# Causal attention core: values product three steps behind the scores instead of two

**Trace summary.** The page is one execution under the profiler, slowest core; times in us unless marked ns, Lnnn a source line. Parts: engine busy times, 40 slices in busy tenths (PEclk is TensorE's granted clock), DMA queues, the critical chain, the costliest instruction groups (busy, mean ns, idle before and its releaser), DMA issues. The chain is left out here.

```text
span 1226.5 us, 20053 instructions
## 1 busy us (share of the span) xinstructions
PE 1090.9 (89%) x5654; PEld 713.9 (58%) x5655; DVE 906.4 (74%) x1780; ACT 704.5 (57%) x1223; POOL 532.0 (43%) x524
## 2 busy tenths in 40 slices
PE   5989999999297899999998898999999929888598
PEld 4857777777183233333335685777777715466454
DVE  6978888887577888888843697888888755535632
ACT  4157888887243377777773415878888714324152
POOL 4337666664655133332221433666666562230200
PEclk9989999999697699999999898999999968989799
DMA  9468999864717111222000566899976470000001
GB/s 346 145 234 201 255 233 262 190 110 62 212 40 180 34 29 36 50 38 35 4 1 1 192 221 234 203 246 270 261 146 108 65 212 1 1 1 1 0 1 69
DMA packets 61655, 151.14 MB, mean 123 GB/s; under 512 B 11072, under 2 KB 15872, under 8 KB 57088
## 3 DMA queue, kind: packets, MB, share of 16 engines
q1 hardware_dynamic: 38064, 95.77, 23.8%
q0 software_dynamic: 21056, 50.07, 21.1%
q10 hardware_dynamic: 2448, 4.26, 0.9%
HBM read 104.89 MB, written 44.97 MB: 122 GB/s over the span
## 5 line engine op out<-in xcount | busy, mean ns | idle before, releaser
L830 POOL DMA_INDIRECT moe_acc_rows<-xn,moe_token_of x94 | 207.4, 2207 | 148.5 <-ACT xn L935 128.2
L990 DVE TENSOR_TENSOR moe_w_lo<-moe_raw,moe_w_hi 128x1536 fp32r<-128x1536 f32 x92 | 161.9, 1759 | 59.7 <-ACT moe_w_hi L924 57.7
L2064 ACT ACTIVATE causal_prob<-causal_sc 128x512 f32<-128x512 f32 (+3 forms) x384 | 165.6, 492 | 60.8 <-PE causal_sc L1970 58.7
L924 ACT CAST moe_w_hi<-moe_raw 128x1536 fp32r x92 | 135.7, 1475 | 76.1 <-issue 74.5
L854 PE MATMUL moe_gu<-moe_w_hi,xt_hi 128*128 128x512 f32 x282 | 150.1, 532 | 0.6 <-DVE moe_w_lo L990 0.6
L1951 PE MATMUL causal_mx<-ks,causal_qs 96*128 96x512 bf16 (+3 forms) x384 | 130.5, 353 | 11.5 <-PEq L1560 6.5
L1970 PE MATMUL causal_sc<-causal_qs,ks 99*128 99x512 bf16 (+3 forms) x384 | 120.4, 333 | 3.9 <-ACT causal_prob L2064 1.8
L854 PE MATMUL moe_gu<-moe_w_hi,xt_lo 128*128 128x512 f32 x282 | 112.2, 398 | 0.0
L854 PE MATMUL moe_gu<-moe_w_lo,xt_hi 128*128 128x512 f32 x282 | 111.3, 395 | 0.0
L1902 POOL TENSOR_SCALAR_AFFINE_SELECT causal_prob<-causal_prob 128x512 f32<-128x512 f32 x64 | 40.7, 636 | 155.6 <-ACT causal_prob L2064 155.6
L846 PE MATMUL moe_gu<-moe_raw,xn 128*128 x188 | 98.0, 603 | 3.2 <-ACT moe_w_hi L907 1.9
(11 more groups left out here) (323 smaller groups left out, 2681.9 us busy)
## 6 DMA issues: line engine op xcount, KB each, us to landing
moe_raw<-in_w_gu SPq DMA_DIRECT2D x34, 1024.0 KB
moe_raw<-in_w_down SPq DMA_DIRECT2D x34, 512.0 KB
causal_qs<-causal_parts SPq DMA_DIRECT2D x48, 128.0 KB, 3.7
moe_acc_rows<-moe_zeros SPq DMA_DIRECT2D x2, 2304.0 KB
moe_acc_rows<-x SPq DMA_DIRECT2D x18, 256.0 KB
moe_xn_rows<-xn SPq DMA_DIRECT2D x2, 2048.0 KB, 10.8
x<-moe_acc_rows SPq DMA_DIRECT2D x16, 256.0 KB, 6.6
xn<-moe_acc_rows ACTq DMA_DIRECT2D x16, 256.0 KB, 7.2
```

Source lines behind the costliest of these rows:

```text
L830: pool.indirect_dma_start(acc_rows[a], bass.IndirectOffsetOnAxis(ap=token_of[:, b - 3:b - 2].bitcast(U32), axis=0), out_rows[(b - 3) % OUT ...
L924: nc.scalar.copy(w_hi[1 - s][:, :, :], raw[:, bass.ds(at + SPLIT_AT, GU_COLS - SPLIT_AT)].rearrange("p (k n) -> p k n", k=SPLIT)).then_inc ...
L990: nc.vector.tensor_tensor(w_lo[1 - s][:, :, :], raw[:, bass.ds(at + SPLIT_AT, GU_COLS - SPLIT_AT)].rearrange("p (k n) -> p k n", k=SPLIT), ...
L2064: nc.scalar.activation(prob[u % PROBS][:, h, o:CH], sc[(u * QPK + h) % BANKS][:, o:CH], ACT.Exp, scale=SCALE).then_inc(exp_done, 1)
```

**Old kernel.**

| what | value |
|---|---|
| time, median of 3 | 1231.0 us |
| the profiled execution, its time | 1228.28 us |
| its span | 1226.5 us |
| its granted TensorE clock, mean | 0.937 |
| TensorE busy | 1090.9 us (89%) |
| VectorE busy | 906.4 us (74%) |
| ScalarE busy | 704.5 us (57%) |
| GpSimd busy | 532.0 us (43%) |
| exponentials of the causal core (L2064), 384 | 165.6 us |
| its scores (L1970), 384 | 120.4 us |
| scores for its maxima (L1951), 384 | 130.5 us |
| its values products (L1987), 768 records | 81.8 us |

**Task.**

```python
qkv = einsum('bsh,oh->bso', layernorm(x), w_qkv) + b_qkv      # 8 groups of 4 q, 1 k, 1 v
q, k = rope(q), rope(k)
scores = einsum('bqhd,bkhd->bhqk', q, repeat(k, 4)) / 16
probs = softmax(where(causal, scores, min))
ctx = einsum('bhqk,bkhd->bqhd', probs, repeat(v, 4))
x = x + ctx.reshape(B, S, 512) @ w_dense.T + b_dense
```

**Modification.** The number of probability buffers rises from 3 to 4, and the distance between the scores of a step and its values product from 2 steps to 3. The copy of `po`, its transposes and the normalisation move one step later with it, and so do the transposes and the copy of the next group's first maxima. The second maxima (u == 1 on TensorE, u == 2 on ScalarE) stay where they are.

```diff
-            PROBS = 3
+            PROBS = 4
+            LAG = PROBS - 1
...
-                                if h == 2 and u >= 2:
-                                    values(g, u - 2)
+                                if h == 2 and u >= LAG:
+                                    values(g, u - LAG)
                                 elif h == 2 and not first:
-                                    values(g - 1, NS - 2 + u)
+                                    values(g - 1, NS - LAG + u)
...
-                            if u == 3 and not first:
+                            if u == LAG + 1 and not first:
                                 pe.wait_ge(neg_read, g * NCH + 2)
                                 turn_output(g - 1, 1)
-                            if u == C0 + 1 and more:
+                            if u == C0 + 2 and more:
                                 pe.wait_ge(ctx_done, g * NCH + 1)
                                 turn_maxima(g + 1, 0)
-                            if u == C0 + 4:
+                            if u == C0 + LAG + 2:
...
-                    values(KV - 1, NS - 2)
-                    values(KV - 1, NS - 1)
+                    for u in range(NS - LAG, NS):
+                        values(KV - 1, u)
...
-                            if some(g * NS + u - 1):
-                                act.wait_ge(pv_done, g * NS + u - 1)
+                            if some(g * NS + u - PROBS + 2):
+                                act.wait_ge(pv_done, g * NS + u - PROBS + 2)
...
-                            if u == 1 and not first:
+                            if u == LAG - 1 and not first:
                                 read_output(g - 1, 1)
-                            if u == C0 + 1:
+                            if u == C0 + LAG - 1:
                                 read_output(g, 0)
-                            if u == C0 + 2 and more:
+                            if u == C0 + LAG and more:
                                 read_maxima(g + 1, 0)
...
-                            if u == 4 and not first:
+                            if u == LAG + 2 and not first:
                                 normalise(g - 1, 1)
-                            if u == C0 + 5:
+                            if u == C0 + LAG + 3:
                                 normalise(g, 0)
```

**Effect.** Run time went up by 0.69%.

The kernel became slower: 1237.63 us against 1229.52 us, medians of 6 runs each (1234.2 to 1239.93 and 1227.8 to 1231.83). The ratio is 1.0069, with a 95% interval of 1.0055 to 1.0084, some 8 us.

What follows compares the result with a forecast made beforehand. No engine in the causal core has much room, TensorE being busiest; up to 0.8 us gain minus 0.5 us per head nets 0.2 to 0.3, about 2 us over seven or eight heads, less 0.5 us: 1229.5 us, range 1222 to 1236.

Steps and rivals of the forecast that it cites:

- No work disappears, and waits for probabilities or buffers are not the limit: Causal core: values hardly wait for probabilities or exponentials for free buffers, so the fourth buffer alone should give nearly nothing.
- The first four steps of a head gain up to 0.8 us, because their products have fewer columns and the transposes leave them: Steps 0 to 3: products lose 0.22 us and output transposes of 0.6 us leave; gain up to 0.8 us per head.
- The two waits of VectorE in those steps: First four steps of a head: VectorE waits for maxima matmuls, 0.55 and 0.58 us, just where the work was to shrink.
- The last four steps gain the same 0.22 us of product: Last four steps of a head: 0.22 us more product work, part of the 0.5 us per head taken back.
- The transposes were booked as 0.6 us that leaves step 3 for step 4: Output transposes, 0.6 us of TensorE work, move from step 3 to step 4, part of the first steps' gain.
- The copy of the output takes up to 0.58 us back, and is the strongest way to end slower, 1236 us: Steps 3 and 7: product stands 0.58 us behind the output copy, starving VectorE; 0.6 us times eight heads, about 1236 us.
- Three products instead of two behind the last scores cost 0.5 us: End of the core: three values products remain behind the last scores, costing some 0.5 us once.

**Why the prediction was wrong.**

It forecast 1229.5 us, 0.2 to 0.3 us less per head. Measured were 1237.63 us, and 1.06 us more per head, 31.44 against 30.38 us.

The main cause of the slowdown: one step more of distance leaves TensorE's work the same, but puts it into other steps, out of places where it filled waits and into places where it adds to them. Two parts of the change do this, and each was run without the other. With only the column counts of the values products moved by one step (and the key blocks not added up), a head took 31.05 us, 0.67 us more (ratio 1.0041, 1.0024 to 1.0058). With only the output transposes, their normalisation and the turning and reading of the next head's first maxima one step later, it took 30.88 us, 0.50 us more (ratio 1.0066, 1.0042 to 1.0091). The whole core took 4.3 and 4.4 us more in these two, against 8.3 us for the full change. Each alone lengthened steps 8 to 11 by 0.59 to 0.62 us, both together by 0.82 us; they overlap, so they are no sum.

Point by point:

- *No work disappears, and waits for probabilities or buffers are not the limit.* This held. Busy times over a head hardly changed, and in the changed kernel ScalarE still waits for scores and not for the values product. The fourth buffer with the old distance was not run, so its own effect is argued from the traces and not shown.

- *The first four steps of a head gain up to 0.8 us, because their products have fewer columns and the transposes leave them.* This is the step that failed. The four steps took 9.63 us before and 9.74 us after. Less TensorE work stood there, but step 4 can't begin before the negated maxima have come by DMA, and that chain was almost the limit already. (These maxima, of the second query half, are turned on TensorE in step 1, copied by ScalarE in step 2 and brought into the query rows by three DMAs.) Before, ScalarE's copy of the maxima ended at 542.67 us and the first score of step 4 began 3.08 us later, right behind the transposes. After, the copy ended at 545.73 us, and the timeline shows the score waiting for the DMA until 3.00 us after it. First the two rows before, then three after:

```profile
542.11 0.56 ACT L2049 COPY causal_neg_turned<-causal_small 12x512 bf16<-12x512 bf16 x1
...
545.75 0.38 PE L1970 MATMUL causal_sc<-causal_qs,ks 99*128 99x512 bf16 x1
```

```profile
545.17 0.56 ACT L2050 COPY causal_neg_turned<-causal_small 12x512 bf16<-12x512 bf16 x1
545.75 1.82 SPq L1851 DMA_DIRECT2D causal_qs<-causal_neg_turned  x3
548.73 0.39 PE L1971 MATMUL causal_sc<-causal_qs,ks 99*128 99x512 bf16 x1 [0.30 <-DMA causal_qs<-causal_neg_turned]
```

  The kernel with the late transposes alone shows the same 3.00 us (544.71 to 547.71 us), and so do, within 0.01 us, the other five kernels that were run, whatever stood in front of step 4. The way of the maxima itself was not changed in any run, so that it is the limit is read from these equal times and from the printed waits. So 0.08 us was all that could be won behind that copy, and the copy itself ended 0.19 us later within the head (6.74 against 6.55 us after its first score), as products of 256 and 512 columns in place of 512 and 128 now stand ahead of it in steps 0 and 1. Together that is the 0.11 us by which the four steps grew. The two waits of VectorE in those steps, on which the forecast built, were real, but a second limit lay right behind them; of their 1.13 us nothing was saved.

- *The last four steps gain the same 0.22 us of product.* Mis-sized. Their products went from 512, 384, 512 and 256 columns to 512, 512, 384 and 512: in sum a 512-column product (1.06 us) for a 256-column one (0.64 us), 0.42 us more. Measured with the transposes at their old steps, 0.62 us. The other 0.2 us is the wait for VectorE in step 11: in step 10 TensorE got through a 384-column product sooner, VectorE did not reduce its four 512-column maxima sooner, and TensorE met it in step 11. The forecast had no term for steps 4 to 7, whose products fell from 1408 to 1280 columns; with the transposes at their old steps they took 0.14 us less, in the changed kernel 0.13 us more. With the transposes at their old steps, moving the single product of step 11 two scores earlier took 0.53 us per head away and brought the whole kernel to a ratio of 0.9995 (0.9981 to 1.0008).

- *The transposes were booked as 0.6 us that leaves step 3 for step 4.* They can't be booked so, and those of the first half, which the change moves from step 8 to step 9, had no term at all. Moved back alone, the first half's transposes gave 0.20 us and the second half's 0.24 us per head, against the 0.43 us between their start and the next score. For the first half's, steps 8 and 9 did give 0.40 us, and step 11 took 0.19 of it back. Ahead of the 256-column step 9 they had covered 0.4 us in which TensorE waits anyway for exponentials and maxima; behind it they cover nothing.

- *The copy of the output takes up to 0.58 us back, and is the strongest way to end slower, 1236 us.* The mechanism is there, 0.27 us of idle time ahead of the product in step 3, but it cost little or nothing: with the copy at its old place and only the widths shifted, the first four steps took 9.82 us, no less than the changed kernel's 9.74 us. They end at the DMA wait in both. At step 7 the product started 1.05 us after the copy had ended and did not wait for it. That the time came out near 1236 us is no support for this way.

- *Three products instead of two behind the last scores cost 0.5 us.* Over-sized: from the last score to the first matmul behind the core it took 4.22 us before and 4.37 us after, 0.15 us more. What the forecast didn't have is the last head ahead of that score, 26.89 us against 25.21, with a fall of the granted clock in it (below).

The forecast added durations of work that moved. What it lacked was a table of the twelve steps with, for each, TensorE's work beside VectorE's and the waits of both. The profile's busy share couldn't give that: TensorE showed 9.47 to 10.83 us busy in every third before, nearly all of the time, since the modelled ends of pipelined matmuls cover the gaps. The Trainium skill, Perfetto Trace Analysis, section Identifying the Most-Contended Engine, says that matmul busy time is no good measure of how near TensorE is to its limit, because pipelined instructions look smaller in the trace. This trace agrees that it is no good measure, but here it errs the other way: step 9 of the kernel with the transposes late shows TensorE busy for 2.55 of its 2.61 us, while its starts show 0.4 us of wait.

**What to carry to other kernels.**

A deeper software pipeline also shifts which piece of work meets which step. Where steps differ in width, list what each engine has to do in each step for both distances before forecasting, and look for the wide item that lands in the narrow step. Ask of each piece on the path whether it fills a wait where it stands: if so, it is free there and can cost its full time elsewhere, and its old wait stays. A saving in one stretch counts only up to the next thing that the stretch ends on, here a DMA that was 0.08 us from being the limit.

**What was not expected of the hardware.**

In the changed kernel's last head the granted clock fell from the full 2.4 GHz towards its lower level of 1.2 GHz for some microseconds, though it had been full in the steady heads. The stretches, three microseconds each:

```profile
636.00:639.00 3.00, 2.97 (x26) 0.94 (x26) 0.00 (x0) 2.36 (x7) 0.74 (x2) 1.00 0.00 0
639.00:642.00 3.00, 2.27 (x12) 0.54 (x13) 0.00 (x0) 1.76 (x8) 1.47 (x3) 0.80 0.01 4
642.00:645.00 3.00, 3.00 (x16) 0.82 (x16) 0.00 (x0) 1.85 (x4) 0.64 (x1) 0.63 0.00 0
645.00:648.00 3.00, 2.80 (x19) 0.98 (x17) 0.68 (x2) 2.87 (x6) 0.14 (x1) 1.00 0.00 0
```

It came with two short gaps of TensorE in step 3 of that head, 0.36 us for an exponential and 0.33 us for the copy of the output. The 512-column product behind them took 1.59 us for its eight records, against 1.07 us at full clock, and the 384-column product after it 1.22 us against 0.85: 0.9 us in these two alone. With only the second half's transposes back at their old step the clock stayed at 1.00 there and the last head took 25.61 us instead of 26.89 us, with all transposes back 25.39 us. So most of the 1.68 us that the last head lost may be the clock's; it was not separated.

The fall doesn't belong to the change, though. With only the first half's transposes back it came later in the head, to 0.75 and 0.68. With all transposes back and the product of step 11 moved, the fastest of these kernels, it came too: 0.50 and 0.93 in the 6 us from 636 us on, in a last head of 26.08 us. The Trainium skill, TensorE: Matmul & The Clock Gate, section What's actually happening, says that the slow state is the default and activity lifts it. What TensorE did before the falls fits that but does not explain them. The stretch in which the clock began to fall in the changed kernel had 2.27 of 3 us busy, and the stretch ahead of the fall to 0.50 had 2.24. With all transposes back and nothing else moved, a stretch with the same 2.24 us kept the full clock, and so did the 3 us behind it. What decides is not shown by these runs.
